# A four-layer transformer kernel: the first layer's value and band matmuls of four heads emitted together, one pair of heads later

## The chip, the cores and the metric

The kernel runs on one core of a Trainium2 chip. A core has five engines that run their own instruction streams and meet at semaphores: TensorE (PE: matmuls, and PEld: their weight loads), VectorE (DVE), ScalarE (ACT), GpSimd (POOL), and SyncE (SP), which here only issues DMAs. The metric is the device time of one execution in microseconds.

## The reference, cut to what matters

Eight sequences (b) of 512 tokens with 128 channels pass through attention, a gated feed-forward part, a second attention and a mixture of experts, with a residual and a layer norm after each. The change touches the first attention:

```python
scores = einsum('bhid,bhjd->bhij', q, k) + einsum('bhid,ijd->bhij', q, rel_k[rel_idx])   # 16 heads of 8
attn = softmax(where(causal, -inf, scores) / sqrt(8), axis=-1)
ctx = einsum('bhij,bhjd->bhid', attn, v) + einsum('bhij,ijd->bhid', attn, rel_v[rel_idx])
x = layernorm(x + ctx @ W_o + b_o)
# then: feed-forward with a gate (layer 0), attention with 8 heads of 128 (layer 1), 2 of 8 experts (layer 1)
```

`rel_idx` is clipped at 16, so that only a band of 16 keys beside the diagonal has values of its own in `rel_k` and `rel_v`.

## The kernel before

**Turns.** Layer 0 of sequence b runs together with layer 1 of sequence b-1 and with the projections ("pre") of sequence b+1. One such turn stands eight times in the program: a main stage, in which 64 score tiles of layer 0 are worked off, and a closing stage ("post": context, output projection, layer norm, feed-forward, layer norm), which is one chain of dependent steps. In turn 0 there is no layer 1 yet. After the last turn come layer 1 of the last sequence, the expert tiles of the first seven sequences, and a tail, in which the expert tiles of the last sequence run between the gathers of the results (`combine`).

**What sets the order.** Each engine runs through the steps of layer 0 (list a, `MAIN`) and through those of layer 1 and pre (list b); strings such as `TENSOR_ORDER` say how many steps of either are taken in turn ("a2 b2 a5"), one string for each engine. `VECTOR_TAIL`, `SCALAR_TAIL` and `POOL_TAIL` do so for the tail (a: gathers and norms, 8 steps for a sequence; b: expert tiles, 3 steps for a tile). Nothing is reordered after that: each engine works its list in order.

**Layer 0, main stage.** A unit u is one head and one tile of 128 queries (t = 0 to 3, with t+1 tiles of keys); a pair p is two heads of the same t, and 32 pairs make a sequence: four groups of four heads, in each t = 0 to 3, for each t the pairs q = 0 and 1. For a unit the engines do this:

- `scores` (PE, L632 and L634): a 48-row matmul of up to 512 columns and a mask matmul, into one of two PSUM banks, u % 2. It waits for the exponential of unit u-2.
- `unit_max` (DVE, L1109 and L1113): the band correction is added, then the maximum taken.
- `exp0` (ACT, L922), then `turn_prob` (PE, L646): t+1 transposes into the single bank TB; then the copy to `probT` (L942 on ACT for the first head of a pair, L1143 on DVE for the second).
- `window` (POOL, L518 and L521): the band of `probT`, into `pwin`, once for a pair.
- `values` (PE, L662) and `bands` (PE, L671 and L676), once for a pair: matmuls with 32 columns of weights. Head c of a group writes the PSUM partitions 32c to 32c+31 of the bank XB, so that each head has a strip of 32 columns of the array. The fp32 matmul is two records in the trace.

`values` of pair p stood after the transposes of pair p+1, `bands` of pair p in the pair after that. `probT` and `pwin` had two buffers. When a group of four heads is complete, ACT copies XB (`ctx_copy`, L929). At the end `close` (L682 and L686) forms the sums and the rotated values over the strips of three groups, then of the fourth; DVE takes the reciprocal (L1146).

**Layer 1** adds on PE: L736 and L737 scores, L749 transposes, L758 values, L821 queries, L839 output projection, L616 transposes of rows. Pre has L774, L775 and L777 (projections), L788 (64 small matmuls `rotk`) and L801 (transposes of `cT`, the transposed correction).

Of the kernel before, what the change touches and what calls it, by code (L numbers as in the profile page):

```python
# [38 lines left out]
HEADS = 2 * PAIRS  # L39
H1 = 8  # L40
# [30 lines left out]
    a2 b2 a5 b3 a11 b1 a9 b1 a3 b1 a3 b2 a3 b2 a3 b2 a3 b2 a3 b1 a8 b3 a4 b3 a3 b1 a1 b2 a4 b1 a1 b2 a12 b2 a3 b3 a3  # L71
    b1 a6 b3 a6 b3 a6 b1 a6 b2 a2 b2 a4 b1 a3 b1 a2 b2 a4 b3 a5 b3 a1 b2 a1 b1 a2 b1 a1 b1 a1 b1 a1 b3 a5 b5 a1 b2
    a1 b1 a1 b1 a1 b2 a1 b1 a5 b3 a2 b3 a3 b1 a2 b2 a1 b3 a6 b2 a1 b3 a3 b1 a3 b3 a1 b2 a2 b1 a2 b5 a1 b1 a1 b1 a1
    b1 a3 b3 a3 b3 a2 b1 a4 b4 a7 b5 a1 b1 a2 b5 a6"""
# [11 lines left out]
    b13 a8 b9 a8 b9 a8 b9 a8 b8 a32"""  # L86
POOL_ORDER = """
    a2 b1 a1 b3 a194 b119 a6 b10 a7"""
# [3 lines left out]
    a4 b7 a8 b9 a8 b9 a8 b9 a8 b14 a26"""  # L92
VECTOR_ORDER = """
    a2 b2 a5 b2 a6 b1 a11 b1 a9 b4 a3 b2 a3 b2 a3 b2 a3 b1 a4 b3 a2 b1 a6 b3 a4 b1 a5 b2 a7 b3 a5 b1 a3 b2 a4 b3 a8
    b1 a3 b2 a1 b2 a6 b2 a6 b2 a5 b2 a3 b1 a3 b1 a1 b2 a2 b3 a4 b3 a2 b3 a3 b1 a1 b2 a2 b3 a4 b3 a2 b4 a3 b2 a3 b3
    a3 b3 a1 b3 a2 b1 a3 b1 a1 b1 a5 b3 a1 b1 a2 b2 a3 b3 a1 b1 a2 b2 a4 b6 a2 b4 a3 b1 a3 b5 a4 b6 a6 b3 a7 b3 a1
    b1 a1 b1 a1 b1 a1 b2 a7"""
# [3 lines left out]
    b1 a1 b3 a1 b1 a2 b2 a2 b3 a1 b3 a4 b2 a1 b1 a2 b3 a1 b3 a4 b2 a1 b1 a2 b3 a1 b3 a4 b2 a1 b1 a2 b3 a1 b3 a4 b2  # L101
    a1 b1 a2 b4 a1 b1 a24"""
# [9 lines left out]
def build(nc, x, first, second, wq1, wk1, wv1, wo1, wg, we, c_pe, c_pe0, out):  # L112
    ctx = ExitStack()
    with ctx:
# [54 lines left out]
        cT = sb("cT", [P, HALF, N])  # L169
# [3 lines left out]
        pwin = sb("pwin", [P, 2, 2, WIN])  # L173
        probT = sb("probT", [P, 2, 2, TT, P])
# [49 lines left out]
        cT_flat, bandT_flat = cT[:].rearrange("p a n -> p (a n)"), bandT[:].rearrange("p a n -> p (a n)")  # L224
# [19 lines left out]
        a1 = q1  # L244
# [134 lines left out]
        def closed_group(i):  # L379

            p = i - 1
            return p // (2 * TT) - 1 if p % (2 * TT) == 0 and p else None
# [109 lines left out]
        def _(pool):  # L492
# [19 lines left out]
            def window(b, p):  # L512
# [3 lines left out]
                if p >= 2:  # L516
                    pool.wait_ge(band_mm, units(b, PAIRS, p - 1))
                ins = pool.tensor_tensor(pwin[:, p % 2, :, 0:P], probT[:, p % 2, :, t, :],  # L518
                                         nearT[:, 0:P].unsqueeze(1).broadcast_to([P, 2, P]), ALU.mult)
                if t:  # L520
                    ins = pool.tensor_tensor(pwin[:, p % 2, :, P:WIN], probT[:, p % 2, :, t - 1, 0:R],  # L521
                                             nearT[:, P:WIN].unsqueeze(1).broadcast_to([P, 2, R]), ALU.mult)
                ins.then_inc(pwin_ready, 1)

            def copy_v(b, k):
                pool.wait_ge(v_ev, b + 1)
                if b:
                    pool.wait_ge(val_mm, units(b - 1, PAIRS, PAIRS // 2 * (k + 1)))
# [10 lines left out]
            def step_a(b, kind, i):  # L539
# [6 lines left out]
                if kind == "value" and i == PAIRS // 2 + 4 and b + 1 < NB:  # L546
                    copy_v(b + 1, 0)
                if kind == "band" and i == PAIRS + 1 and b + 1 < NB:
                    copy_v(b + 1, 1)
# [63 lines left out]
        def _(pe):  # L613
# [35 lines left out]
            def values(b, p):  # L649
                g, t, q, h, n, w0 = pair(p)  # L650
                pe.wait_ge(pT_ev_a, units(b, PAIRS, p + 1))
                pe.wait_ge(pT_ev_v, units(b, PAIRS, p + 1))
                if p % (PAIRS // 2) == 0:
                    pe.wait_ge(v_copied, units(b, 2, 2 * p // PAIRS + 1))
                if p == 0 and b:
                    pe.wait_ge(x1T_ev, b)
                elif p and p % (2 * TT) == 0:
# [8 lines left out]
            def bands(b, p):  # L666
                g, t, q, h, n, w0 = pair(p)
                pe.wait_ge(pwin_ready, units(b, PAIRS, p + 1))
                for par in range(2):
                    s = STRIP * (2 * q + par)  # L670
                    ins = pe.matmul(psa[s:s + STRIP, XB, P * t:P * t + P], pick, pwin[:, p % 2, par, 0:P],  # L671
                                    start=False, stop=(t == 0))
                if t:
                    for par in range(2):
                        s = STRIP * (2 * q + par)
# [794 lines left out]
```

## Time and profile before

| | |
|---|---|
| time, median of 3 (lowest to highest) | 1889.26 us (1888.76 to 1889.8) |
| the profiled execution | 1889.0 us, span of its trace 1887.2 us |
| PE busy | 1579.9 us, 84% |
| DVE busy | 1135.0 us, 60% |
| ACT busy | 878.3 us, 47% |
| POOL busy | 688.8 us, 37% |
| turn 0, main stage | 30 to 128 us |
| turn 3, main stage and closing stage | 536 to 683, 683 to 725 us |

All times of rows are microseconds from the start of the trace. The granted clock (PEclk) is TensorE's share of full speed: 1.00 is 2.4 GHz and 0.50 is 1.2 GHz, its two levels; other values are means over a stretch that had both. A matmul's busy time has its way through the array in it, so that matmuls that follow each other overlap: what one costs is read from start to start.

### The profile page before, as it was taken

The numbers are of one execution on the slowest core, as the hardware profiler recorded it, in microseconds if no ns is written. First come the engines' busy times: TensorE is split into PE (matmuls) and PEld (weight loads), VectorE is DVE, ScalarE is ACT, GpSimd is POOL, SyncE is SP. The second block draws the span as 40 slices with busy tenths as digits, with TensorE's granted clock in tenths as the row PEclk, the third lists the DMA queues.
The fourth block names the chain that finished last, engine by engine and source line by source line (L and its number), as shares of the span: only waits on it lengthen the run. The fifth ranks groups of instructions, "written<-read, shape, count | busy, mean of one in ns | idle before, by whom it ended". The sixth has DMA issues, their size and how long they took to land. (4 is left out here: it accounts for less than half of the span.)

```text
span 1887.2 us, 40037 instructions
## 1 busy us (share of the span) xinstructions
PE 1579.9 (84%) x13868; PEld 1117.8 (59%) x13868; DVE 1135.0 (60%) x3165; ACT 878.3 (47%) x2103; POOL 688.8 (37%) x1035
## 2 busy tenths in 40 slices
PE   5986999699969996999699969996999685998540
PEld 3554667467746774677467746773677364776330
DVE  4766765776577657765776577656765642333453
ACT  2542574257425742574257425742573271665220
POOL 4543331533153315332533253324321202443664
PEclk7997999799979996999799969996999797999775
DMA  4930000000010001000000000000000000221211
GB/s 162 408 123 23 19 1 19 34 16 4 18 35 14 6 18 35 12 8 18 35 12 7 18 29 10 10 18 12 2 1 2 27 1 15 59 60 43 73 57 47
DMA packets 59924, 71.23 MB, mean 38 GB/s; under 512 B 9168, under 2 KB 50128, under 8 KB 59600
## 3 DMA queue, kind: packets, MB, share of 16 engines
q1 hardware_dynamic: 51408, 58.18, 9.0%
q0 software_dynamic: 4096, 8.40, 1.5%
q8 instruction: 116, 1.90, 0.4%
q10 hardware_dynamic: 4224, 2.10, 0.4%
q14 instruction: 80, 0.66, 0.1%
HBM read 31.15 MB, written 37.49 MB: 36 GB/s over the span
## 5 line engine op out<-in xcount | busy, mean ns | idle before, releaser
L518 POOL TENSOR_TENSOR pwin<-probT,second_sb 128x256 f32<-128x256 f32 x256 | 166.3, 650 | 740.9 <-DVE probT L1143 739.8
L922 ACT ACTIVATE prob<-psa,negmax 128x384 f32<-128x384 f32 (+3 forms) x512 | 266.8, 527 | 149.8 <-DVE negmax L1113 145.9
L1109 DVE TENSOR_TENSOR psa<-psa,corr 128x144 f32<-128x144 f32 (+1 forms) x512 | 159.1, 311 | 207.8 <-PE psa L634 203.2
L1113 DVE TENSOR_REDUCE negmax<-psa 128x1 f32<-128x384 f32 (+3 forms) x512 | 251.5, 491 | 17.5
L646 PE MATMUL psa<-first_sb,prob 128*128 128x128 f32 x1280 | 236.7, 284 | 8.1 <-DVE probT L1143 4.3
L507 POOL TENSOR_TENSOR corr<-cN,second_sb 128x288 f32<-128x288 f32 (+1 forms) x256 | 197.4, 772 | 19.8 <-DVE psa L1109 12.0
L942 ACT ACTIVATE probT<-psa 128x128 f32<-128x128 f32 (+3 forms) x256 | 111.9, 437 | 190.9 <-PE psa L646 184.7
L662 PE MATMUL psa<-probT,vp 128*32 128x128 f32 x2560 | 192.8, 281 | 1.2 <-ACT ctx_all L929 0.9
L632 PE MATMUL psa<-ks,qs 48*128 48x384 bf16 (+3 forms) x512 | 162.2, 317 | 37.3 <-ACT prob L922 31.0
L758 PE MATMUL psb<-p1T,v 128*128 128x128 f32 x1280 | 187.6, 277 | 0.1
L736 PE MATMUL psb<-k,q 128*128 128x128 f32 (+3 forms) x512 | 185.7, 446 | 1.2 <-DVE q L1280 0.9
L646 PEld LDWEIGHTS psa<-first_sb,prob 128*128 128x128 f32 x1280 | 148.1, 145 | 50.9 <-issue 39.6
L977 ACT ACTIVATE p<-p,ri 128x128 f32<-128x128 f32 (+3 forms) x256 | 142.9, 559 | 66.3 <-DVE ri L1194 64.7
L758 PEld LDWEIGHTS psb<-p1T,v 128*128 128x128 f32 x1280 | 164.3, 193 | 3.0 <-issue 2.5
L1189 DVE TENSOR_REDUCE nm<-psb 128x1 f32<-128x128 f32 (+3 forms) x256 | 123.2, 481 | 55.6 <-PE psb L737 54.2
L970 ACT ACTIVATE p<-psb,nm 128x128 f32<-128x128 f32 (+3 forms) x256 | 133.5, 522 | 38.9 <-DVE nm L1189 34.1
L1143 DVE COPY probT<-psa 128x128 f32<-128x128 f32 (+3 forms) x256 | 123.9, 484 | 41.6 <-PE psa L646 39.9
L662 PEld LDWEIGHTS psa<-probT,vp 128*32 128x32 f32 x2560 | 121.9, 110 | 44.7 <-issue 39.8
L749 PE MATMUL psb<-first_sb,p 128*128 128x128 f32 x640 | 117.8, 282 | 10.0 <-ACT p1T L1024 5.9
L634 PE MATMUL psa<-causal,ident_b 128*128 128x128 bf16 x512 | 120.4, 235 | 0.0
L632 PEld LDWEIGHTS psa<-ks,qs 48*128 48x128 bf16 x512 | 47.8, 93 | 117.8 <-issue 56.9
L593 POOL TENSOR_TENSOR probT<-prob,qs 128x352 f32<-128x352 f32 x78 | 72.2, 929 | 105.0 <-ACT qs L1047 97.1
(212 smaller groups left out, 2706.7 us busy)
## 6 DMA issues: line engine op xcount, KB each, us to landing
sent<-x SPq DMA_DIRECT2D x37, 512.0 KB, 13.5
qk_parts<-p SPq DMA_DIRECT2D x16, 384.0 KB, 2.9
qs<-qk_parts SPq DMA_DIRECT2D x192, 32.0 KB
ks<-qk_parts SPq DMA_DIRECT2D x192, 32.0 KB
ks<-sent SPq DMA_DIRECT2D x78, 64.0 KB, 1.7
sent<-ks SPq DMA_DIRECT2D x78, 64.0 KB, 1.6
we_sb<-in_we SPq DMA_DIRECT2D x1, 4352.0 KB, 16.0
x_sb<-in_x SPq DMA_DIRECT2D x8, 256.0 KB, 2.7
```

What stands on the lines that cost most here:

```text
L507: pool.tensor_tensor(corr[:, p % 2, :, w0:WG, :], cN[:, b % 2, t, h:h + 2, :].unsqueeze(2).broadcast_to([P, 2, WG - w0, R]), near[:, w0:WG ...
L518: ins = pool.tensor_tensor(pwin[:, p % 2, :, 0:P], probT[:, p % 2, :, t, :], nearT[:, 0:P].unsqueeze(1).broadcast_to([P, 2, P]), ALU.mult)
L632: pe.matmul(scores_at(u)[:, 0:n], qs[s:s + KS, h // 2, P * t:P * t + P], ks[s:s + KS, h // 2, 0:n], start=True, stop=False)
L646: ins = pe.transpose(psa[:, TB, P * j:P * j + P], prob[:, u // 2 % 2, u % 2, P * j:P * j + P], ident[:])
L662: ins = pe.matmul(psa[s:s + STRIP, XB, P * t:P * t + P], vp[:, j, h + par, :], probT[:, p % 2, par, j, :], start=(j == 0), stop=False)
L736: pe.matmul(scores1_at(b, w)[:, 0:n], q1[:, h, P * t:P * t + P], k1[:, 0:n], start=True, stop=False)
L758: ins = pe.matmul(psb[:, XB, P * t:P * t + P], v1[:, j, :], p1T[:, w % 2, j, :], start=(j == 0), stop=(j == t))
L922: act.activation(prob[:, u // 2 % 2, u % 2, 0:n], scores_at(u)[:, 0:n], ACT.Exp, bias=negmax[:, u // 2, u % 2:u % 2 + 1]).then_inc(exp_don ...
L970: act.activation(p1[:, w % 3, 0:n], scores1_at(b, w)[:, 0:n], ACT.Exp, bias=nm1[:, w:w + 1], accum_out=rs1[:, w:w + 1]).then_inc(e1_done, 1)
L977: act.activation(p1[:, w % 3, 0:n], p1[:, w % 3, 0:n], ACT.Copy, scale=ri1[:, w:w + 1]).then_inc(n1_ready, 1)
L1109: dve.tensor_tensor(scores_at(u)[:, n - nw:n], scores_at(u)[:, n - nw:n], corr[:, u // 2 % 2, u % 2, w0:WG, :].rearrange("p w r -> p (w r) ...
L1113: dve.tensor_reduce(negmax[:, u // 2, u % 2:u % 2 + 1], scores_at(u)[:, 0:n], AX.X, ALU.max, negate=True).then_inc(max_ready, 1)
```

## The change

- `values` and `bands` are emitted for a quad, the two pairs of one t (four heads), in one block: all `values`, heads innermost, then all `bands`. The block stands after the transposes of the first pair of the next quad. There are 16 such blocks in a turn where there were 64.
- `probT` and `pwin` have three buffers (`HELD`); the waits for a free buffer are counted in quads (`quads_before`).
- `cT` loses its own memory and lies in the first two rows of `q1`, the queries of layer 1; `res_c` of the tail, which lay in `cT`, moves with it.
- Seven order strings are new: the four with `ORDER` in their name, and `SCALAR_TAIL`, `POOL_TAIL` and `VECTOR_TAIL`. `TENSOR_TAIL` and the strings for the stage after the last turn are as before.

```diff
+QUADS = PAIRS // 2
+HELD = 3
 TENSOR_ORDER = """
-    a2 b2 a5 b3 a11 b1 a9 b1 a3 b1 a3 b2 a3 b2 a3 b2 a3 b2 a3 b1 a8 b3 a4 b3 a3 b1 a1 b2 a4 b1 a1 b2 a12 b2 a3 b3 a3
+    a1 b1 a1 b4 a4 b1 a2 b1 a2 b3 a2 b2 a2 b1 a1 b1 a1 b1 a1 b1 a3 b1 a2 b3 a2 b3 a1 b3 a2 b2 a1 b1 a3 b6 a3 b3 a1
...
 POOL_TAIL = """
-    a4 b7 a8 b9 a8 b9 a8 b9 a8 b14 a26"""
+    a4 b7 a8 b6 a8 b6 a8 b6 a8 b6 a8 b9 a8 b8 a10"""
...
-        cT = sb("cT", [P, HALF, N])
-        pwin = sb("pwin", [P, 2, 2, WIN])
-        probT = sb("probT", [P, 2, 2, TT, P])
+        pwin = sb("pwin", [P, HELD, 2, WIN])
+        probT = sb("probT", [P, HELD, 2, TT, P])
-        a1 = q1
+        a1, cT = q1, q1[:, 0:HALF, :]
...
-        for p in range(PAIRS):
-            MAIN += [("score", 2 * p + 2), ("turn", 2 * p), ("band", p), ("score", 2 * p + 3), ("turn", 2 * p + 1), ("value", p)]
-        MAIN += [("value", PAIRS)]
-        MAIN += [("band", PAIRS), ("band", PAIRS + 1)]
+        for k in range(QUADS):
+            MAIN += [("score", 4 * k + 2), ("turn", 4 * k), ("score", 4 * k + 3), ("turn", 4 * k + 1), ("value", k)]
+            MAIN += [("score", 4 * k + 4), ("turn", 4 * k + 2), ("score", 4 * k + 5), ("turn", 4 * k + 3)]
+        MAIN += [("value", QUADS)]
+        def quads_before(b, p):
+            return units(b, QUADS, (p - HELD) // 2 + 1)
...
                 for j in range(t + 1):
-                    for par in range(2):
-                        s = STRIP * (2 * q + par)
-                        ins = pe.matmul(psa[s:s + STRIP, XB, P * t:P * t + P], vp[:, j, h + par, :], probT[:, p % 2, par, j, :],
+                    for c in range(HG):
+                        p, s = 2 * k + c // 2, STRIP * c
+                        ins = pe.matmul(psa[s:s + STRIP, XB, P * t:P * t + P], vp[:, j, HG * g + c, :], probT[:, p % HELD, c % 2, j, :],
                                         start=(j == 0), stop=False)
...
-                if kind == "band":
-                    if i >= 2:
-                        bands(b, i - 2)
                 if kind == "value" and i:
                     values(b, i - 1)
+                    bands(b, i - 1)
...
-                    if i >= 4:
-                        act.wait_ge(val_mm, units(b, PAIRS, i // 2 - 1))
-                        act.wait_ge(pwin_ready, units(b, PAIRS, i // 2 - 1))
+                    if i // 2 >= HELD:
+                        act.wait_ge(val_mm, quads_before(b, i // 2))
+                        act.wait_ge(pwin_ready, units(b, PAIRS, i // 2 - HELD + 1))
```

**Order on PE in the middle of turn 3.** Rows give the line, the operation, what it writes and reads, the size, and how often it stands in a row. `ks,qs` with `psa` are scores of layer 0, `first_sb,prob` its transposes, `probT,vp` values, `pwin` bands; rows with `psb` are layer 1. Lines of the changed kernel are higher by four here. Before, between a t = 3 and a t = 0 tile:

```order
L646 MATMUL psa<-first_sb,prob 128x128 x4
L671 MATMUL psa<-pwin,second_sb 32x128 x2
L676 MATMUL psa<-pwin,second_sb 32x16 x2
L632 MATMUL psa<-ks,qs 128x128
L634 MATMUL psa<-causal,ident_b 128x128
L646 MATMUL psa<-first_sb,prob 128x128 x4
L662 MATMUL psa<-probT,vp 32x128 x8
L632 MATMUL psa<-ks,qs 128x128
L634 MATMUL psa<-causal,ident_b 128x128
L646 MATMUL psa<-first_sb,prob 128x128
L671 MATMUL psa<-pwin,second_sb 32x128 x2
L676 MATMUL psa<-pwin,second_sb 32x16 x2
```

After, at a t = 3 quad:

```order
L636 MATMUL psa<-ks,qs 128x512
L638 MATMUL psa<-causal,ident_b 128x128
L650 MATMUL psa<-first_sb,prob 128x128 x4
L666 MATMUL psa<-probT,vp 32x128 x12
L675 MATMUL psa<-pwin,second_sb 32x128 x4
L680 MATMUL psa<-pwin,second_sb 32x16 x4
L751 MATMUL psb<-first_sb,p 128x128 x2
L760 MATMUL psb<-p1T,v 128x128
```

A block of values or of bands followed nearly each transposed unit, with two heads in it; now one block with four heads holds both, and most transposes are followed by a score or by layer 1.

**Order on PE at the end of turn 3's main stage** (`wo_sb` is layer 1's output projection, `ctx_all` the closing sums, `first_sb,x` the transposes of layer 1's result, `wg_sb` its gate). Before:

```order
L839 MATMUL psb<-wo_sb,q 128x128 x32
L646 MATMUL psa<-first_sb,prob 128x128 x4
L662 MATMUL psa<-probT,vp 32x128 x16
L671 MATMUL psa<-pwin,second_sb 32x128 x2
L676 MATMUL psa<-pwin,second_sb 32x16 x2
...
L682 MATMUL psa<-ctx_all,second_sb 32x512 x3
L686 MATMUL psa<-ctx_all,rel_turn 32x32 x48
L616 MATMUL psb<-first_sb,x 128x128 x4
L682 MATMUL psa<-ctx_all,second_sb 32x512
L686 MATMUL psa<-ctx_all,rel_turn 32x32 x16
L849 MATMUL psb<-wg_sb,yT 128x8 x4
```

After:

```order
L650 MATMUL psa<-first_sb,prob 128x128 x4
L841 MATMUL psb<-wo_sb,q 128x128 x32
L666 MATMUL psa<-probT,vp 32x128 x16
L675 MATMUL psa<-pwin,second_sb 32x128 x4
L680 MATMUL psa<-pwin,second_sb 32x16 x4
L686 MATMUL psa<-ctx_all,second_sb 32x512 x3
L690 MATMUL psa<-ctx_all,rel_turn 32x32 x48
L686 MATMUL psa<-ctx_all,second_sb 32x512
L690 MATMUL psa<-ctx_all,rel_turn 32x32 x16
L620 MATMUL psb<-first_sb,x 128x128 x4
L851 MATMUL psb<-wg_sb,yT 128x8 x4
```

The last transposes went ahead of the output projection, and the transposes of layer 1's result went behind the fourth group's sums.

**Order on PE at the start of turn 3** (`xT` projections of pre, `qkT,rotk` its small matmuls). Before:

```order
L774 MATMUL psb<-xT,first_sb 128x512
L775 MATMUL psb<-xT,first_sb 128x512
L777 MATMUL psb<-first_sb,xT 128x128 x4
L632 MATMUL psa<-ks,qs 128x128
L634 MATMUL psa<-causal,ident_b 128x128
L646 MATMUL psa<-first_sb,prob 128x128
L632 MATMUL psa<-ks,qs 128x128
L634 MATMUL psa<-causal,ident_b 128x128
L646 MATMUL psa<-first_sb,prob 128x128
L788 MATMUL psb<-qkT,rotk 64x32 x64
```

After:

```order
L776 MATMUL psb<-xT,first_sb 128x512
L777 MATMUL psb<-xT,first_sb 128x512
L779 MATMUL psb<-first_sb,xT 128x128 x4
L790 MATMUL psb<-qkT,rotk 64x32 x64
L636 MATMUL psa<-ks,qs 128x128
L638 MATMUL psa<-causal,ident_b 128x128
L650 MATMUL psa<-first_sb,prob 128x128
L636 MATMUL psa<-ks,qs 128x128
L638 MATMUL psa<-causal,ident_b 128x128
L650 MATMUL psa<-first_sb,prob 128x128
L803 MATMUL psb<-first_sb,q 128x128 x8
```

The small matmuls of pre went ahead of all but the first two scores, and the transposes of `cT`, which stand in `q1` now, from behind the eighth score (not shown) to right behind the second transposed unit.

## Rows read from the trace of the kernel before

**Rows 1.** Stretches: length; busy, count of PE, PEld, DVE, ACT, POOL; PEclk; DMA:

```profile
30.00:128.00 98.00, 90.34 (x904) 56.10 (x904) 68.75 (x164) 48.19 (x102) 50.62 (x86) 0.91 0.74 290
536.00:683.00 147.00, 140.29 (x1259) 95.01 (x1259) 102.96 (x267) 90.06 (x224) 56.72 (x94) 0.97 0.05 15
...
734.00:747.00 13.00, 12.39 (x169) 7.90 (x169) 10.19 (x21) 5.83 (x14) 8.00 (x9) 0.50 0.20 74
747.00:873.00 126.00, 124.48 (x1068) 84.59 (x1069) 85.91 (x227) 82.86 (x208) 42.01 (x78) 1.00 0.03 8
```

**Rows 2.** What PE waited for from 536 to 683: total, times, longest:

```profile
PE psa L632 <- ACT prob L922: 3.6, 1, 3.6
```

**Rows 3.** PE in order of time, turn 3: start, us, what, count:

```profile
576.95 0.85 PE L662 MATMUL psa<-probT,vp 128*32 128x128 f32 x12
577.73 0.23 PE L632 MATMUL psa<-ks,qs 48*128 48x128 bf16 x1
...
579.37 0.41 PE L671 MATMUL psa<-pwin,second_sb 128*32 128x128 f32 x4
...
579.77 0.23 PE L632 MATMUL psa<-ks,qs 48*128 48x128 bf16 x1
...
580.78 1.07 PE L662 MATMUL psa<-probT,vp 128*32 128x128 f32 x16
581.78 0.23 PE L632 MATMUL psa<-ks,qs 48*128 48x128 bf16 x1
...
583.35 0.22 PE L737 MATMUL psb<-causal,ident_b 128*128 128x128 bf16 x1
583.50 0.23 PE L632 MATMUL psa<-ks,qs 48*128 48x128 bf16 x1
```

**Rows 4.** PE in order of time, closing sums of turn 3:

```profile
696.87 0.62 PE L682 MATMUL psa<-ctx_all,second_sb 128*32 128x512 f32 x2
...
697.73 2.26 PE L686 MATMUL psa<-ctx_all,rel_turn 128*32 128x32 f32 x96
...
699.98 0.66 PE L616 MATMUL psb<-first_sb,x 128*128 128x128 f32 x4
700.57 1.04 PE L682 MATMUL psa<-ctx_all,second_sb 128*32 128x512 f32 x2
...
701.45 1.97 PE L686 MATMUL psa<-ctx_all,rel_turn 128*32 128x32 f32 x32
```

**Rows 5.** DVE by line, 30 to 128: count, busy, mean ns, idle before:

```profile
L1113 DVE TENSOR_REDUCE negmax<-psa 128x1 f32<-128x128 f32 (+3 forms) x63 | 30.7, 488 | 2.1
L1109 DVE TENSOR_TENSOR psa<-psa,corr 128x144 f32<-128x144 f32 (+1 forms) x63 | 19.6, 312 | 22.6 <-PE psa L634 20.5 <-POOL corr L507 1.1
L1143 DVE COPY probT<-psa 128x128 f32<-128x128 f32 (+3 forms) x30 | 14.1, 469 | 1.6 <-PE psa L646 1.4
```

**Rows 6.** PE in order of time, turn 0, one group of heads apart:

```profile
85.35 0.23 PE L632 MATMUL psa<-ks,qs 48*128 48x128 bf16 x1
...
107.36 0.23 PE L632 MATMUL psa<-ks,qs 48*128 48x128 bf16 x1
```

**Rows 7.** PE in order of time, start of turn 4, with its idle time:

```profile
733.58 0.29 PE L632 MATMUL psa<-ks,qs 48*128 48x128 bf16 x1 [4.32 <-ACT prob L922]
...
735.74 3.64 PE L788 MATMUL psb<-qkT,rotk 32*64 32x32 f32 x128 [0.52 <-ACT qkT L994]
```

**Rows 8.** POOL in order of time, tail: the first gather of four sequences:

```profile
1798.13 1.10 POOL L606 DMA_INDIRECT vp<-sent,rows  x1 [0.20 <-issue]
...
1816.78 1.10 POOL L606 DMA_INDIRECT vp<-sent,rows  x1 [0.20 <-issue]
...
1850.82 1.10 POOL L606 DMA_INDIRECT vp<-sent,rows  x1 [0.20 <-issue]
...
1866.00 1.10 POOL L606 DMA_INDIRECT vp<-sent,rows  x1 [0.20 <-issue]
```

More of the change, by code:

```diff
@@ L85 @@
 SCALAR_TAIL = """
-    b13 a8 b9 a8 b9 a8 b9 a8 b8 a32"""
+    b13 a8 b6 a8 b6 a8 b6 a8 b6 a8 b7 a8 b4 a16"""
 POOL_ORDER = """
-    a2 b1 a1 b3 a194 b119 a6 b10 a7"""
+    b1 a2 b3 a145 b119 a6 b10 a7"""
 POOL_LAST = """
@@ L91 @@
 POOL_TAIL = """
-    a4 b7 a8 b9 a8 b9 a8 b9 a8 b14 a26"""
+    a4 b7 a8 b6 a8 b6 a8 b6 a8 b6 a8 b9 a8 b8 a10"""
 VECTOR_ORDER = """
[L94 to L97, printed above, removed]
+    b2 a2 b3 a3 b1 a5 b4 a2 b2 a2 b1 a1 b2 a2 b1 a2 b1 a2 b4 a2 b2 a1 b2 a2 b2 a4 b9 a2 b1 a1 b1 a2 b1 a2 b3 a2 b1
+    a2 b2 a1 b2 a5 b1 a4 b3 a5 b3 a3 b1 a1 b1 a2 b1 a4 b3 a3 b1 a4 b2 a4 b3 a1 b2 a4 b1 a4 b3 a1 b1 a9 b2 a5 b3 a4
+    b1 a2 b1 a2 b1 a2 b2 a2 b1 a1 b1 a4 b2 a4 b3 a1 b1 a4 b1 a1 b1 a1 b2 a2 b1 a1 b6 a2 b3 a2 b4 a2 b1 a3 b5 a5 b9
+    a4 b3 a1 b1 a2 b2 a1 b2 a7"""
 VECTOR_LAST = """
@@ L379, in closed_group @@
         def closed_group(i):
-            p = i - 1
-            return p // (2 * TT) - 1 if p % (2 * TT) == 0 and p else None
+            return i // TT - 1 if i % TT == 0 and i else None
+        def quads_before(b, p):
+            return units(b, QUADS, (p - HELD) // 2 + 1)
         def lead1(b):
@@ L545, in step_a @@
                     copy_v(0, 1)
-                if kind == "value" and i == PAIRS // 2 + 4 and b + 1 < NB:
+                if kind == "value" and i == QUADS // 2 + 2 and b + 1 < NB:
                     copy_v(b + 1, 0)
-                if kind == "band" and i == PAIRS + 1 and b + 1 < NB:
+                if kind == "value" and i == QUADS and b + 1 < NB:
                     copy_v(b + 1, 1)
@@ L647, in turn_prob, with values @@
                 ins.then_inc(pT_mm, 1)
[L649 to L655, printed above, removed]
+            def values(b, k):
+                g, t = k // TT, k % TT
+                pe.wait_ge(pT_ev_a, units(b, PAIRS, 2 * k + 2))
+                pe.wait_ge(pT_ev_v, units(b, PAIRS, 2 * k + 2))
+                if k % (QUADS // 2) == 0:
+                    pe.wait_ge(v_copied, units(b, 2, 2 * k // QUADS + 1))
+                if k == 0 and b:
@@ L656, in values @@
                     pe.wait_ge(x1T_ev, b)
-                elif p and p % (2 * TT) == 0:
+                elif k and t == 0:
                     pe.wait_ge(ctx_ev, units(b, G0, g))
                 for j in range(t + 1):
-                    for par in range(2):
-                        s = STRIP * (2 * q + par)
-                        ins = pe.matmul(psa[s:s + STRIP, XB, P * t:P * t + P], vp[:, j, h + par, :], probT[:, p % 2, par, j, :],
+                    for c in range(HG):
+                        p, s = 2 * k + c // 2, STRIP * c
+                        ins = pe.matmul(psa[s:s + STRIP, XB, P * t:P * t + P], vp[:, j, HG * g + c, :], probT[:, p % HELD, c % 2, j, :],
@@ L663, in values, with bands @@
                                         start=(j == 0), stop=False)
                 ins.then_inc(val_mm, 1)
[L666 to L671, printed above, removed]
+            def bands(b, k):
+                g, t = k // TT, k % TT
+                pe.wait_ge(pwin_ready, units(b, PAIRS, 2 * k + 2))
+                for c in range(HG):
+                    p, s = 2 * k + c // 2, STRIP * c
+                    ins = pe.matmul(psa[s:s + STRIP, XB, P * t:P * t + P], pick, pwin[:, p % HELD, c % 2, 0:P],
@@ L672, in bands @@
                                     start=False, stop=(t == 0))
                 if t:
-                    for par in range(2):
-                        s = STRIP * (2 * q + par)
-                        ins = pe.matmul(psa[s:s + STRIP, XB, P * t:P * t + R], pick, pwin[:, p % 2, par, P:WIN],
+                    for c in range(HG):
+                        p, s = 2 * k + c // 2, STRIP * c
+                        ins = pe.matmul(psa[s:s + STRIP, XB, P * t:P * t + R], pick, pwin[:, p % HELD, c % 2, P:WIN],
@@ L947, in step_a @@
                     exp0(b, i + 2)
-                if kind == "band" and closed_group(i) is not None:
+                if kind == "value" and closed_group(i) is not None:
                     ctx_copy(b, closed_group(i))
@@ L1139, in step_a @@
                     dve.wait_ge(pT_mm, units(b, HEADS, i + 1))
[L1140 to L1143 removed]
+                    if i // 2 >= HELD:
+                        dve.wait_ge(val_mm, quads_before(b, i // 2))
+                        dve.wait_ge(pwin_ready, units(b, PAIRS, i // 2 - HELD + 1))
+                    dve.tensor_copy(probT[:, i // 2 % HELD, 1].rearrange("p j i -> p (j i)")[:, 0:n], psa[:, TB, 0:n]).then_inc(pT_ev_v, 1)
                 if kind == "post" and i == 2:
```

36 lines of the change are left out of this document (16 added, 20 removed).

## The prediction, made before the run

> **What bounds the kernel now.** I read first the busy time by stretch [rows 1]. In the main stage of turn 3 PE is busy 140.29 of 147 us, DVE 102.96, ACT 90.06, POOL 56.72; once the clock is full, PE has 124.48 of 126. Then what PE waited for there: its longest wait is 3.6 us, at the very start of the turn [rows 2]; that is over half of the 6.7 us of idle time in the stretch. So PE's own work sets a main stage from turn 1 on, and a piece of PE work that goes is gone from the time, as long as no wait takes its place. Two stretches are different. In turn 0 layer 1 is missing: PE has 90.34 of 98, but in bits that follow on other engines' steps. The closing stages and the tail are chains, to which the removed matmuls do not belong. Last I read PE in order of time, from start to start, since the busy time of pipelined matmuls overlaps.
>
> **Removed: half of the small matmuls' time.** Two heads' values share the array before, four after. Twelve values take 576.95 to 577.73, 0.78 us, sixteen 1.00 us [rows 3]. With two records a matmul and two strips at once, twelve records are six slots and sixteen are eight: 0.22 us for two slots, 0.11 a slot, 0.055 a record of 128 columns. Does a slot stay 0.11 with four strips? The closing sums show it: three strips of 512 columns take 0.86 us, one strip 0.88 [rows 4]. For rotk's short matmuls, in two strips and with two records each, 128 records take 3.64 us, 28.4 ns a record [rows 7]; with three strips 96 take 2.25 us, 23.4 ns, and one strip alone has 61.6 [rows 4]. At the worst of these, 28.4 ns a record with four in a slot, a slot is 0.114: 0.5 us a turn more. I take 0.11. A turn has 160 value matmuls (10 pairs of query and key tiles, 16 heads), thus 320 records: 160 slots before, 80 after, −8.8 us. Bands of 128 columns: 64 slots to 32, −3.5. Bands of 16 columns: 48 slots to 24; the block at 579.37 lasts 0.40 us [rows 3], of which the wide bands have 0.22, and less a mode change (below) the two short slots have 0.09 with their fill, of which I count 0.02 a slot, −0.5.
>
> **Removed: mode changes.** When the matmuls change between 32-column strips, scores (48 rows) and full width, the next starts later than its size says. The mask matmul at 583.35 has 128 columns, 0.055, and the score behind it starts 0.15 later [rows 3]: 0.095 us a change. The sixteen values agree: 1.00 less eight slots is 0.12. Counted in the whole order of a turn (fourth turn, of which the change's section shows pieces): entries into 32-column blocks 63 before, 17 after; exits from them to full width 21 and 8, to scores 42 and 9; full width to scores 20 and 53; scores to full width 64 and 64; rotk 2 and 2. That is 212 and 153, 59 changes less, −5.6 us. In turn 0, 197 and 151, −4.4.
>
> Work that goes: 8.8 + 3.5 + 0.5 + 5.6 = 18.4 us in each of seven turns, 17.2 in turn 0.
>
> The Trainium skill, page "TensorE: Matmul & The Clock Gate", section "Part 3: Packing small matmuls — row/col tiling", has three column tiles of 512 columns at 2.38 times the rate of one, not three times. By that a slot with all strips would be 0.11 × 3/2.38 = 0.139, some 3.2 us a turn dearer, and the sum by it 26 us higher. The row of three strips, 0.86 beside 0.88, disagrees, so I leave it out of the sum.
>
> **Closing stage.** The transposes L616 at 699.98, 0.59 us up to the fourth group's sums [rows 4], leave that path: the sums of the fourth group and the reciprocal come that much earlier, −0.6 a turn in seven turns.
>
> **Added: waits that the removed work covered.** In a block, four heads' probabilities must be copied and windowed; the block comes one pair later for that, and with three buffers the copies of that pair need not wait for it. What is still in the way is DVE and the chain from score to exponential to transposes. Turn 0 shows it. A group of heads lasts 22.0 us there [rows 6]. PE's own work in it by the prices above: 40 transposes and 48 strip slots of values and bands, 88 × 0.11 = 9.7, short bands 0.2, 5,120 columns of scores 2.2, masks 0.9, and 49 mode changes 4.7, in all about 18 to 19 us; it has 3 to 4 us of waits. After, it is 4.3 less (17.2 over four groups), 14.4. DVE's layer-0 work over 30 to 128 is 30.7 + 19.6 + 14.1 = 64.4 us [rows 5], with some 2.2 of gaps between them 66.6, 16.7 a group: DVE becomes the tighter of the two. I take 18.5 a group, so that turn 0 gains 4 × 3.5 = 14 of its 17.2 (DVE alone sets it: 21; the waits stay long: 8).
>
> In turns 1 to 7 layer 1's matmuls fill such gaps. In the new order four of sixteen quads have no more than 2 us of them; I charge each what turn 0 shows, (18.5 − 14.4)/4 = 1.0 us, +4 a turn. Bounds: 0, if neighbouring work covers it, and 10, if ten quads lose 1 us. DVE has 103 us of work for a stage of about 131, so it does not become the bound as a whole.
>
> **Moved.** Start of a turn: rotk's 3.64 us [rows 7] went ahead of the first transposes. PE idles 4.32 us there, waiting for the exponential, whose chain comes from the layer norm; after, rotk waits for the queries' evacuation about as long, but what stands behind it gets its inputs in this time. I take 0 a turn (−1 to +3). The clock is 0.50 from 734 to 747 [rows 1], and was so before rotk. cT in q1 is written behind the previous turn's last read of it on PE, which stands earlier in PE's own list, so it adds no wait. The window takes its time on POOL, which is busy 56.72 of 147 [rows 1]; the pair between hides it. In the last quad of a half the copy of the next values waits longer on POOL, with nothing of the path behind it. If these covers are gone, the loss falls under the rival of half the gain.
>
> Tail: the same sixteen expert tiles stand between the gathers, two to a sequence first instead of three. A sequence with three tiles takes 18.65 us (1798.13 to 1816.78), one with none 15.18 [rows 8]: 1.16 a tile. At that price any spreading of the same tiles sums to the same: 0. Bounds −6 (two tiles hide in the gathers) and +2 (one or two tiles more near the end).
>
> **Sum.** Seven turns × (18.4 + 0.6 − 4.0 = 15.0) = 105, turn 0 14, tail 0: 119. The profiled execution took 1889.0 us (span 1887.2); 1889.0 − 119 = 1770. The median of the runs is 0.26 above it, which changes nothing. From the bounds of waits, start and tail the forecast's own range is 1752 to 1795.
>
> **The rivals.**
> - *Waits eat half.* The chain through DVE sets ten quads and not four: 10 us of waits a turn instead of 4, and turn 0 gains 8. 7 × (19 − 10) + 8 = 71, so 1818, and up to 1846 if each such quad loses 1.4 us. For it: DVE has 70% before already, and PE's slack of 5% leaves little in which to see what its waits would be. Against it: buffers get more, not fewer.
> - *All of it.* No new waits in turns 1 to 7, and turn 0 falls to 16.7 us a group: 7 × 19 + 21 − some 5 for the start = 149, 1740. Against it: turn 0's waits.
> - *Two strips at a time only.* The change does not do what it says: slots stay as many, and only 59 mode changes and the closing 0.6 go: 7 × 6.2 and turn 0's 4.4 are 48, less some 5 of waits: 43 us, 1846. Against it: the three-strip row.
> - *Slower, by the clock.* PE with more pauses is granted 0.50 within main stages. A stretch such as that of 734 to 747, 13 us at half, gives back 6.5 us of work; it follows a closing stage in which PE mainly waited [rows 1, 7]. Three of these a turn are 19.5 us, over eight turns 156: 1889 − 119 + 156 = 1926. It decides from 119/6.5 = 18 such stretches, a little over two a turn. Against it: the clock stays at 1.00 in the main stage, and PE would still be busy some nine tenths of it. The Trainium skill, "TensorE: Matmul & The Clock Gate", section "HAM oscillation — how this bites in real kernels", tells of a kernel in which the pauses between short bursts of matmuls bring the clock down again and again; by that rule this is the way to a slower kernel, and only the return of the clock within a turn would show it here.
> - *No change.* Bands that wait 1 us for the windows in each of 16 blocks of 8 turns cost 128 us and eat all of it, 1890. Against it: the pair between.
>
> **How the numbers follow.** Chances: forecast 0.61 (1770), waits eat half 0.15, all of it 0.12, two strips 0.05, clock 0.05, no change 0.02. Faster by over 0.2% (about what a measurement of this kernel can tell from no change) hold the forecast, half, all and two strips, 0.93; within 0.2% 0.02; slower 0.05. The range reaches down to below the full gain, 1736, and up to the near end of the first rival, 1820; beyond it lie two strips, the clock, no change and the farther half of that rival, near 0.2.
>
> **What would show it.** A block of values of t = 3, 32 matmuls, lasting about 1.8 us and not 3.6 shows the strips; fewer starts with 0.1 us to spare between a score and a block show the mode changes. The main stage of turn 3 should fall from 147 to some 132 us, with PE's waits on DVE and ACT up from under 7 to about 10 us, and a turn's period from 189 to 174. A group in turn 0 should last 18 to 19 us, with DVE busy almost throughout. The reciprocal should follow the third group's sums by 0.6 us less, the gathers in the tail should be some 17 us apart at first, and PEclk should be at 1.00 from soon after the start of a turn. The forecast is wrong if bands wait for windows, if values keep their slots, if many quads wait for DVE, or if the clock falls inside the main stage.

## The result, and the profile after

The changed kernel takes 1808.91 us, median of 4 runs (1804.63 to 1809.31), 0.957 times the kernel before (95% interval 0.9554 to 0.9587): 80 us less. The forecast was 119 us less, 1770; the measured time lies inside its range of 1736 to 1820, but outside the forecast's own 1752 to 1795, and nearest to the rival in which waits eat half. Where the 39 us between went is not where that rival had put them. So it is in part luck that the range held: its upper end was drawn for waits in turns 1 to 7, and most of the loss lies in turn 0.

The page of the changed kernel, parts 1 and 2 (span; busy time; busy share and clock in 40 slices):

```profile
span 1807.4 us, 39893 instructions
PE 1479.9 (82%) x13868; PEld 1055.7 (58%) x13868; DVE 1133.9 (63%) x3165; ACT 871.5 (48%) x2103; POOL 687.0 (38%) x1035
PE   5987899699969996999699969986997786998532
DVE  4664777677667767785777667766775533333553
PEclk7567899789978996999699969997998997999776
```

PE does as many matmuls as before in 100 us less of busy time. In the row of the clock, the slices that belong to turn 0 (the second to the fourth, 45 to 181 us) are at 5 to 7 tenths.

Where the difference of the two spans lies is read from PE in order of time: the start of each turn's first score, and of the closing sums of the last turn.

| part | before | after | difference | forecast |
|---|---|---|---|---|
| to the first score of turn 1 | 157.4 | 176.1 | +18.7 | −14 |
| turns 1 to 6, first score to first score | 1136.2 | 1057.9 | −78.3 (−13.0 each) | −15 each |
| turn 7, first score to closing sums | 155.9 | 140.0 | −15.9 | −15 |
| from there to the end | 437.7 | 433.4 | −4.3 | 0 |

So turns 1 to 7 did about what was forecast, though not all alike: turns 4 and 6 are shorter by 15.5 us, turns 1, 2, 3 and 5 by 11.6 to 12.1 (why, below). Up to the first score of turn 1, where 14 us were to be gained, 19 were lost: of the 39 us 33 lie there.

The changed kernel by stretches (columns as in [rows 1]): the main stage of turn 0, one group of heads in it, and turn 3 whole, then its part up to the closing sums:

```profile
31.50:152.50 121.00, 108.37 (x987) 64.21 (x990) 70.26 (x168) 50.76 (x104) 50.98 (x90) 0.63 0.62 239
68.30:95.27 26.97, 24.69 (x214) 14.51 (x209) 16.04 (x40) 12.09 (x25) 12.15 (x23) 0.63 1.03 416
530.90:707.80 176.90, 154.62 (x1599) 110.65 (x1598) 125.46 (x348) 94.09 (x233) 67.62 (x109) 0.90 0.06 19
530.90:680.10 149.20, 138.48 (x1412) 98.12 (x1414) 106.27 (x274) 90.88 (x227) 58.13 (x98) 0.94 0.07 21
```

and of the kernel before the group of heads of [rows 6], and turn 3 whole:

```profile
85.35:107.36 22.01, 20.76 (x210) 13.00 (x208) 16.01 (x41) 11.90 (x26) 12.52 (x23) 1.00 0.91 357
536.00:724.50 188.50, 169.65 (x1598) 119.69 (x1597) 125.71 (x348) 95.23 (x233) 66.86 (x108) 0.93 0.06 18
```

In turn 3 PE has 15.0 us less of busy time and 3.4 us more of idle time (18.85 to 22.28), and a granted clock of 0.90 where it was 0.93. The group of turn 0 is what the prediction missed: 26.97 us where it was 22.0, DVE busy for the same 16 us. PE has less to do in it, yet is busy for 24.69 us where it was 20.76, at a mean clock of 0.63 where it was 1.00; its idle time went from 1.25 to 2.28 us only.

The blocks are as they were priced. PE in order of time, the changed kernel in turn 3, a t = 3 quad at full clock (start, us, what, count):

```profile
589.16 1.08 PE L666 MATMUL psa<-probT,vp 128*32 128x128 f32 x32
590.05 0.40 PE L675 MATMUL psa<-pwin,second_sb 128*32 128x128 f32 x8
590.27 0.23 PE L680 MATMUL psa<-pwin,second_sb 128*32 128x16 f32 x8
590.44 0.28 PE L636 MATMUL psa<-ks,qs 48*128 48x256 bf16 x1
```

32 records start to start in 0.89 us: eight slots of 0.11, with four strips in each. (The sign that the prediction named for this, 32 matmuls in 1.8 us, mixed up matmuls and records: 16 matmuls, 32 records, in 0.9 is what it should have said.)

What PE waited for in turn 3 of the changed kernel (total, times, longest), and in the group of turn 0:

```profile
PE psb L790 <- ACT qkT L996: 4.9, 1, 4.9
...
PE psa L650 <- DVE probT L1145: 2.0, 6, 0.6
PE psa L650 <- ACT probT L944: 1.7, 6, 0.5
```

```profile
PE psa L650 <- DVE probT L1145: 1.0, 3, 0.6
PE psa L636 <- ACT prob L924: 0.6, 2, 0.3
PE psa L650 <- ACT probT L944: 0.5, 2, 0.3
```

The wait at the start of the turn changed hands, from the exponential [rows 2] to rotk's input, 4.9 us. The waits for copies of probabilities are new, 3.7 us in a turn; in the group of turn 0 all named waits are 2.1 us, none over 0.6. They do not account for the 5 us by which the group is longer.

### The profile page after: what moved, and what is told of

Same layout as the page of the kernel before. It is cut to its first block, busy times and chain, and to the rows that moved or that the text cites. A ratio compares the mean times of both kernels' runs of the same rounds, so it can differ in the third digit from the quotient of the medians.

```text
span 1807.4 us, 39893 instructions
## 1 busy us (share of the span) xinstructions
PE 1479.9 (82%) x13868; PEld 1055.7 (58%) x13868; DVE 1133.9 (63%) x3165; ACT 871.5 (48%) x2103; POOL 687.0 (38%) x1035
## 4 chain that ended last, share of the span: by engine, by line
PE 70%; DVE 14%; issue 5%; POOL 5%; ACT 4%; DMA 1%; SPq 1%; POOLq 0%; DVEq 0%; ACTq 0%
PE psa L650 9%; PE psb L760 8%; PE psb L738 7%; PE psa L636 5%; PE psa L666 5%; PE psa L886 5%; PE psb L751 4%; PE psa L638 3%; PE psb L823 3%; PE psb L841 3%; PE psa L907 3%; POOL vp L610 2%; DVE probT L1145 2%; PE psa L675 2%; DVE bandT L1148 1%
## 5 line engine op out<-in xcount | busy, mean ns | idle before, releaser
L650 PE MATMUL psa<-first_sb,prob 128*128 128x128 f32 x1280 | 245.9, 292 | 35.6 <-DVE probT L1145 17.6
L886 PE MATMUL psa<-we_sb,qs 128*128 x280 | 103.8, 496 | 0.9 <-ACT qs L1038 0.5
L666 PE MATMUL psa<-probT,vp 128*32 128x128 f32 x2560 | 103.2, 291 | 0.9 <-DVE probT L1145 0.9
## 6 DMA issues: line engine op xcount, KB each, us to landing
sent<-x SPq DMA_DIRECT2D x37, 512.0 KB, 13.7
we_sb<-in_we SPq DMA_DIRECT2D x1, 4352.0 KB, 15.5
```

What stands on the lines that cost most here:

```text
L650: ins = pe.transpose(psa[:, TB, P * j:P * j + P], prob[:, u // 2 % 2, u % 2, P * j:P * j + P], ident[:])
L886: ins = pe.matmul(expert_banks(i)[:, w, 0:HF], up[:, i % 2, HF:HF + P], we_sb[:, bass.ds(at[i] + HF * w, HF)], start=True, stop=True).then ...
```

## Experiments

**Two theories for turn 0.** A, the clock: with so much less to do PE is granted half clock there, and its matmuls at half speed are what makes the group longer. B, the chain: the new order makes PE wait, and the clock merely follows. A filler tells them apart, work for PE that nobody needs: by A it makes the kernel faster, by B slower or no different.

**t0_fill**, three idle transposes (of the identity, into a bank that nobody reads) ahead of each unit of turn 0 from the ninth on:

```diff
+            def fill(bank, n):
+                for k in range(n):
+                    pe.transpose(psb[:, bank, P * (k % TT):P * (k % TT) + P], ident[:], ident[:])
...
                 if kind == "turn":
+                    if b == 0 and i >= 8:
+                        if i == 8:
+                            pe.wait_ge(cN_ev, 4)
+                        fill(0, 3)
                     turn_prob(b, i)
```

> The changed kernel with three idle 128x128 transposes of the identity ahead of each transposed unit of turn 0 from the ninth unit on, into a bank that nobody reads: 168 transposes, 18.5 us of extra work at full clock in turn 0, and no output changes. Theory A: the clock in turn 0 rises to 0.85 or more and the time falls by 12 to 30 us, to 1779 to 1797, though TensorE does more. Theory B: the time rises by between 0 and 18 us, 1809 to 1827.

1795.19 us, 13.7 less than the changed kernel: theory A. Turn 0 falls from 144.6 to 128.6 us, its main stage has a mean clock of 0.90, a group at full clock takes 21.8.

**t0_fill1** and **t0_fill2**, the same with one and two:

> As the run with three idle transposes ahead of each transposed unit of turn 0, but one: 6 us of extra work. There three made a group 21.8 us at full clock with 21.17 us of it busy, so that TensorE's own work without them is about 16.5. Theory A, the clock falls when TensorE has too little to do: one does not hold it, mean clock of the main stage 0.65 to 0.85, time 1797 to 1808. If any filler in front of the wait is enough: clock 0.90, a group 18 to 18.5 us, time 1778 to 1784.

> With two idle transposes: 12 us of extra work. Theory A with the clock held: a group 20.0 us, time 1786 to 1790, better than three (1795.2). If two do not hold the clock: 1796 to 1805.

1791.20 and 1789.44 us. One is enough, and neither expectation of the first run was right: it holds the clock for most of the stage (0.86), which A as written had ruled out, yet a group at full clock takes 21 us, not 18 to 18.5. With two the time is as expected, the group, 21.4 for 20.0, is not. The main stage of turn 0 with one idle transpose, then a group at full clock, with one and with two:

```profile
30.90:134.10 103.20, 91.18 (x1041) 56.14 (x1043) 68.97 (x168) 51.00 (x104) 51.59 (x90) 0.86 0.72 279
```

```profile
87.70:108.78 21.08, 18.76 (x228) 11.58 (x224) 15.71 (x40) 12.07 (x25) 12.46 (x24) 1.00 0.87 338
```

```profile
65.80:87.17 21.37, 20.04 (x252) 12.77 (x241) 15.83 (x40) 12.20 (x25) 12.17 (x23) 1.00 1.03 416
```

PE is busy 1.3 us longer with the second transpose, but the group lasts only 0.3 us longer: with one, PE still has room.

**before_t0_fill1**, the control: the same one transpose in the kernel before, whose turn 0 runs at full clock from 51 us on.

> The kernel before (1889 us) with one idle transpose ahead of each transposed unit of turn 0 from the ninth on, 6 us of extra work. Theory A, the filler gains only by the clock: here turn 0 has the full clock from 51 us on, so nothing is to be gained and the time is the same or longer by up to 6 us, 1889 to 1895. If a filler helps for another reason (it spaces the work of the engines): 1875 to 1885.

1892.73 us, ratio 1.0016 (1.0006 to 1.0025): a little slower. A filler gained nothing where the clock was there already.

**t0_fill1_short_add**, which asks what holds a group at 21 us at full clock:

```diff
+                if b == 0:
+                    nw = R
                 dve.tensor_tensor(scores_at(u)[:, n - nw:n], scores_at(u)[:, n - nw:n],
-                                  corr[:, u // 2 % 2, u % 2, w0:WG, :].rearrange("p w r -> p (w r)"),
+                                  corr[:, u // 2 % 2, u % 2, w0:WG, :].rearrange("p w r -> p (w r)")[:, 0:nw],
                                   ALU.add).then_inc(near_added, 1)
```

> The run with one idle transpose (1791.2 us; a group of turn 0 at full clock 21.1 us, VectorE idle 4.5 us in it), with one more edit: in turn 0 the band correction is added to 16 columns of a unit only and not to 128 to 272, so this kernel leaves out most of the correction of the first sequence. It makes each unit's step on VectorE about 0.2 us shorter. If at full clock the chain from score over VectorE and the exponential to the transposes sets turn 0: a group 17.5 to 20 us, time 1780 to 1788. If TensorE's own work does: groups stay within 0.6 us, 1789 to 1792.

1787.39 us. The add, by lines on DVE, 30 to 128, in this run:

```profile
L1121 DVE TENSOR_TENSOR psa<-psa,corr 128x16 f32<-128x16 f32 x64 | 11.6, 182 | 22.3 <-PE psa L638 18.9 <-POOL corr L511 2.5
```

182 ns where it was 312 [rows 5], 0.13 us a unit and not 0.2, so 2.1 us for the 16 units of a group. The group fell from 21.1 to 20.5, by 0.6. The time fits the first expectation, the group the second. A part of DVE's step is thus on the path, but most is not. Which mixture of PE's own work and the chain makes up the rest is left open.

**t0_two_strips**, meant to give PE its work back in turn 0, heads two by two inside a block:

```diff
-                for j in range(t + 1):
-                    for c in range(HG):
+                for heads in ((0, 1), (2, 3)) if b == 0 else (range(HG),):
+                    for j in range(t + 1):
+                        for c in heads:
```

(and so for the bands).

> The changed kernel (1808.9 us), but in turn 0 alone the blocks run their heads two by two, so two strips at a time; 80 + 48 slots of 0.11 us less a few make 12.8 us more work for TensorE at full clock, and no output changes. Theory A, the clock: four strips leave TensorE so little to do in turn 0 that it is granted 0.50 for most of it (mean 0.63 over the main stage against 0.92 before), and the half clock makes a group of heads last 26 to 27 us; with more work the clock comes back to 0.85 or more, a group falls to 22 or below, and the time falls by 12 to 25 us, to 1784 to 1797. Theory B, the chain: blocks of four heads, one pair later, make TensorE wait for copies and exponentials, and the clock only follows; the clock stays low, turn 0 keeps its length or grows by up to 13 us, 1809 to 1822.

1812.15 us, as theory B had it. But **all_two_strips**, the same in all turns, shows that the edit did not do what it was for:

> The changed kernel with two strips at a time in all turns: new order, buffers and blocks stay, 12.8 us more work for TensorE in each turn. If TensorE's own work bounds turns 1 to 7, as predicted, each of them is longer by 11 to 13 us, and turn 0 moves as in the run with two strips in turn 0 alone: by theory A 1864 to 1880, by theory B 1887 to 1910. If the strips' gain was hidden behind waits, turns 1 to 7 lose less than 6 us each, 1840 to 1850.

1832.61 us: 24 more in all, some 2 to 3 a turn, where two strips at a time would have cost 11 to 13. PE in order of time, a t = 3 quad of turn 3 in this run (L667 values, L677 bands):

```profile
597.33 1.22 PE L667 MATMUL psa<-probT,vp 128*32 128x128 f32 x26
598.27 0.30 PE L677 MATMUL psa<-pwin,second_sb 128*32 128x128 f32 x2
598.37 0.28 PE L667 MATMUL psa<-probT,vp 128*32 128x128 f32 x2
598.41 0.28 PE L677 MATMUL psa<-pwin,second_sb 128*32 128x128 f32 x2
...
598.59 0.28 PE L667 MATMUL psa<-probT,vp 128*32 128x128 f32 x2
...
599.07 0.28 PE L636 MATMUL psa<-ks,qs 48*128 48x256 bf16 x1
```

In the program all values stand ahead of all bands. In the trace bands start between values; by the program's order they are those of heads 0 and 1, and the values those of heads 2 and 3. So the strips run ahead of each other, and the second pair had started while the first still ran. The block takes 1.74 us to the next score, not twice 1.28. So these two runs say little on either theory, and nothing on what four strips are worth.

**split_blocks** keeps them apart: heads 2 and 3 of a quad are emitted behind the next score.

```diff
+                if kind == "score" and i >= 8 and i % 4 == 0 and i // 4 - 1 < QUADS:
+                    values(b, i // 4 - 2, (2, 3))
+                    bands(b, i // 4 - 2, (2, 3))
...
                 if kind == "value" and i:
-                    values(b, i - 1)
-                    bands(b, i - 1)
+                    heads = (0, 1) if i < QUADS else (0, 1, 2, 3)
+                    values(b, i - 1, heads)
+                    bands(b, i - 1, heads)
```

> The changed kernel with heads 2 and 3 of each block behind the score that follows it, so that only two strips can run at a time (with the two halves back to back the second pair of strips started while the first still ran, so that such a run cost only 24 us). 12 us of slots and 2.9 us of mode changes come back in each turn; buffers, order and outputs stay. If four strips and fewer mode changes are what turns 1 to 7 gained: 11 to 15 us more in each, turn 0 between 15 us shorter (the clock comes back) and 8 us longer, 1871 to 1922. If the order of the other work brought the gain: 1815 to 1850.

1920.84 us, 112 more than the changed kernel and 1.0165 times the kernel before (1.0148 to 1.0182). The same stretch, turn 3, and one block in two halves, in this run:

```profile
562.20:753.30 191.10, 168.66 (x1599) 123.02 (x1598) 126.19 (x348) 93.84 (x233) 67.55 (x109) 0.91 0.06 18
```

```profile
623.18 1.07 PE L666 MATMUL psa<-probT,vp 128*32 128x128 f32 x16
624.08 0.39 PE L676 MATMUL psa<-pwin,second_sb 128*32 128x128 f32 x4
...
624.82 1.07 PE L666 MATMUL psa<-probT,vp 128*32 128x128 f32 x16
...
626.09 0.33 PE L650 MATMUL psa<-first_sb,prob 128*128 128x128 f32 x1
```

Turn 3 is 14.2 us longer and PE busy 14.0 us more; turns 1 to 6 are 14.7 longer in the mean (1145.9 us for six, against 1057.9), with 14.9 expected. Sixteen records now take 0.9 us, as long as 32 did. But for the place of half of each block, order, buffers and waits are those of the changed kernel: what turns 1 to 7 gained, they gained by four strips and fewer mode changes together; no run parts the two. Turn 0 is a blow to theory A in its simple form: with two strips PE has about as much to do as before, and still the mean clock of the main stage is 0.78, and turn 0 lasts 150.1 us. Nor is the clock all of it in this run. One of its groups lasts 26.2 us at a mean clock of 0.93, where the kernel before takes 22.0 for about the same work:

```profile
70.42:96.63 26.21, 22.69 (x213) 15.03 (x209) 15.85 (x40) 11.66 (x25) 11.22 (x21) 0.93 1.03 415
```

So the order of this run makes a group longer at nearly full clock too, as theory B has it.

**start_fill** and **start_fill2** try the same cure at the start of the later turns, where the clock is at 0.50 for longer than before in most turns; the first with `fill(XB, 24)` ahead of rotk, the second with 44 there and four ahead of each of the first six units.

> The changed kernel with 24 idle transposes between the projections and the small rotk matmuls of the next sequence, where TensorE waits 4.9 us for the evacuation of the queries; turns 0 to 6, 2.6 us of work at full clock each. No output changes. Theory A at the start of a turn: the second half-clock stretch of a turn (537.6 to 554.6 in turn 3) comes from this wait, and goes or gets shorter; each turn gains 2 to 6 us, 1767 to 1797 in all. Theory B: the start is set by the chain through the evacuation and the exponential, the clock there costs nothing, 1809 to 1815.

> Stronger filling at the start of turns: 44 idle transposes ahead of the rotk matmuls and, from turn 1 on, four ahead of each of the first six transposed units. If the half clock costs time there: mean clock of the first 31.7 us of a turn from 0.73 to 0.90 or more, 2 to 5 us gained a turn, 1774 to 1795. If the start is set by the chain through the evacuation of the queries and VectorE (busy 22.7 of the first 31.7 us): clock up, time 1805 to 1820.

1809.09 and 1824.62 us: no gain, and a loss. The first 31.7 us of turn 3, in the changed kernel and in the second run:

```profile
530.90:562.60 31.70, 25.56 (x221) 15.62 (x220) 22.70 (x48) 8.77 (x19) 15.40 (x19) 0.73 0.12 41
```

```profile
536.50:568.20 31.70, 28.46 (x276) 20.32 (x278) 22.23 (x48) 8.90 (x19) 14.45 (x17) 0.89 0.12 41
```

The clock came up from 0.73 to 0.89, and the turns were none the shorter (177.4 to 177.6 us, against 174.7 to 178.0). What the fillers cost (the 68 transposes of a turn are some 7.5 us of work, an estimate from 0.11 us each) and what the clock gave back cancel, or the clock costs nothing there; these runs don't tell which. The turns of the two kernels speak for the first (below, under "Start of a turn"). Some 6 of the second run's 16 us are lost in turn 0, in which its 44 transposes run too.

**t0_fill_early** adds three idle transposes ahead of each of the first six units of turn 0 to the one ahead of the later ones:

> The changed kernel with one idle transpose ahead of the units of turn 0 from the ninth on (1791.2 us) and three ahead of each of the first six, to hold the clock from the first scores on: between 42 and 59 us it was at 0.50 in the run without them. If the half clock costs time there: 1784 to 1789. If the start of turn 0 is set by the evacuations of the projections: 1790 to 1794.

1790.79 us, between 1783.85 and 1793.23 in four runs. In its profiled execution, the fastest of the four, the clock is up from 45 us on and not from 59, and turn 0 takes 122.9 us, not 127.6; by the medians that gain is not to be seen. Inconclusive.

**old_tails**, the three tail strings of the kernel before in the changed kernel:

> The changed kernel (1808.9 us) with the kernel before's three tail strings, and nothing else. The prediction's term was 0, with bounds of -6 and +2 for the new strings: 1807 to 1815, by the term itself 1809. If the tail's strings brought the 4 us by which the time after the last main stage became shorter: 1812 to 1814.

1809.61 us: no gain or loss by the tail's strings is to be seen, as the term said. Sequences with two tiles stand 17.06 us apart in the changed kernel, with three 18.90 (POOL in order of time, the first gather of four sequences, beside [rows 8]):

```profile
1698.46 1.10 POOL L610 DMA_INDIRECT vp<-sent,rows  x1 [0.20 <-issue]
...
1715.52 1.10 POOL L610 DMA_INDIRECT vp<-sent,rows  x1 [0.20 <-issue]
...
1749.76 1.10 POOL L610 DMA_INDIRECT vp<-sent,rows  x1 [0.20 <-issue]
...
1768.66 1.10 POOL L610 DMA_INDIRECT vp<-sent,rows  x1 [0.20 <-issue]
```

## Why the prediction was right, and where it was wrong

- **Half of the small matmuls' time**: right, in the slot price too. Four strips take 0.11 a slot, 0.89 for eight, and two strips in split_blocks 0.90 for eight. The Trainium skill's 2.38 for three column tiles ("TensorE: Matmul & The Clock Gate", section "Part 3: Packing small matmuls — row/col tiling") was rightly left out of the sum; four strips scale here without that loss. One reading was off, without effect on the sum: rotk's 28.4 ns a record, the "worst" price, was read where the clock was 0.50.
- **Mode changes and the sum of 18.4 a turn**: right as far as it could be undone. Splitting the blocks brings back 14.7 of 14.9 expected, slots and mode changes in one; the price of a mode change alone was not tested. In turn 3 PE's busy time fell by 15.0. Most of what lacks to 18.4 is the lower clock, 0.90 for 0.93, which makes the work that is left longer: PE is busy at half clock for 22.8 us of turn 3, it was 16.4, and half of the difference, 3.2, is an estimate of what that costs.
- **Added waits in turns 1 to 7**, 4 us: 3.4 us more idle time in turn 3. Waits of the transposes for copies of probabilities went from 0.2 to 3.7 us, in twelve short ones and not in four quads; others grew or shrank by less. Right in size.
- **Start of a turn**, 0: rotk waits 4.9 us where the exponential was waited for, about as long, as forecast. What was not seen is the clock: the stretch at 0.50 in the start of turn 3 lasts 17.0 us (537.6 to 554.6), it was 10.2 (545.9 to 556.1). Most of the 2 us a turn by which turns 1 to 6 fell short of 15 goes with it. In the kernel before this stretch is 10.2 us in turns 1, 3 and 5, with main stages (up to the closing sums) of 160.7 to 160.9 us, and 13.7 in turns 2, 4 and 6, with 162.2 to 162.4. In the changed one it is about 17 in turns 1, 3 and 5, with 149.0 to 149.3, and 13.7 in turns 4 and 6, with 147.8; turn 2 has 17 and 3.4 more at 0.50 within the stage, and 151.0. So in either kernel 3.4 us more at 0.50 go with some 1.5 us more of time. And where it is equally long, the sum comes out. The main stage of turn 4, before and after:

```profile
724.55:886.92 162.37, 155.20 (x1409) 107.80 (x1411) 107.58 (x281) 91.97 (x227) 59.23 (x98) 0.96 0.06 19
```

```profile
707.76:855.51 147.75, 137.49 (x1415) 97.35 (x1417) 105.96 (x274) 90.85 (x227) 58.13 (x98) 0.95 0.07 21
```

PE has 17.7 us less of busy time (18.4 forecast) and 3.1 more of idle time (4.0 forecast). That the clock is the cause is a comparison of turns and not an experiment: the run that raised the clock there gained nothing.

- **Closing stage**, −0.6: the reciprocal starts 3.66 us behind the third group's sums, 4.78 before, −1.1. Of that less than half arrives: from these sums to the next turn's first score turns 1 to 6 take 27.33 us in the mean, 27.78 before.
- **Tail**, 0: right. The end became 4.3 us shorter, and the tail's strings can't be told from nothing in that: 434.2 us from the closing sums to the end with the old ones, 433.4 to 434.8 in the runs with the new. Of the 4.3 us 2.9 are there ahead of the tail, at layer 1's last output projection (110.2 us behind the closing sums before, 107.3 after), the reciprocal's 1.1 among them at most; the rest was not followed.
- **Turn 0**, −14: wrong, and the step that failed. "I take 18.5 a group" was made of durations at full clock; it lasted 26 to 27 us at a mean clock of 0.63. The rival of the clock had been written down, but for all main stages, with its price for turns in which layer 1 keeps PE busy. It should have been asked of turn 0 alone, the one main stage in which PE has no other layer to work on and from whose work the change takes 17 us. The fillers show the clock's part: 17.7 us by the medians (1808.91 to 1791.20), 17.0 in the profiled turn 0. With that filler turn 0 takes 127.6 us, where it took 127.2 before the change, so some 16 us of the miss are left. Four times 2.6, some 10 of them, are the group itself: at full clock it lasts 21.1 with a filler of 1.8 us in it, not 18.5 (21.8, 21.4 and 21.1 with three, two and one point to some 20.8 without any, an estimate). So the waits that the removed work left behind were too small in the sum as well. The rest was not followed; part of it may be the half clock at the start of the stage, which lasts to 59 us with the filler and lasted to 51 before. (The prediction's account of a group has a slip: 160 and 64 slots over four groups are 56 strip slots, not 48. Its total of 18 to 19 us is what 56 give, so the forecast is not moved by it.)
- **Why the clock falls in turn 0** is only half settled. That it costs some 17 us is shown by the fillers and their control. That it falls because PE has less work is not: with split blocks PE had the work, and 0.78. In that run PE idles 3.5 us in gaps of over 0.1 us in a group of 26.2, in the kernel before 1.1 of 22.0; so pauses may matter beside the amount. But these gaps are 2.2 us in the changed kernel's group at 0.63 and 2.1 in the group with one idle transpose at 1.00, so their sum does not decide it either. The Trainium skill, page "TensorE: Matmul & The Clock Gate", section "HAM oscillation — how this bites in real kernels", blames pauses between bursts of matmuls. Pauses as long as a burst are not seen here: in the group above no named wait is over 0.6 us, and the clock was still at 0.63. What brings the clock down stays open.

A better version than both kernels: the changed one with one or two idle transposes ahead of each unit of turn 0, 1791.20 and 1789.44 us, 0.9478 (0.9459 to 0.9496) and 0.9476 (0.9448 to 0.9503) of the kernel before.

## What to carry to other kernels

Price a removal at the clock that will be granted without it, stage by stage: a change that takes work from PE can also take its full clock, so that less work takes longer, and a useless transpose can be worth more than it costs. Matmuls in separate 32-column strips are worth putting side by side up to four, with fewer changes of mode between them: undoing both cost 14.7 us a turn here, where a turn takes some 176. Before a run counts as "with half of the concurrency", look in its trace whether the strips really waited for each other.

## What the runs showed of the hardware that was not expected

- Strips run ahead of each other, against the order of the program: bands of heads 0 and 1 started at 598.27, before the last values of heads 2 and 3 at 598.59. Emitting the heads two by two cost 24 us, keeping them apart by a score 112.
- The clock can be low through a whole stage (a mean of 0.63 over turn 0's main stage) though PE shows as busy for most of it, 24.69 of 26.97 us in one group. One idle transpose a unit (0.11 us) lifts that mean to 0.86, and that of a group to 1.00.
